# Indirect transfers spread over quarters, bias preparation and residual moved, roots' estimate from ScalarE, last norm in six groups

## The diff under test

- GpSimd waits, ahead of each pair of scatters, until TensorE has the scores of the same quarter. This holds as long as there are scores to compute, so for the first five of nine batches.
- Turning and folding the value bias moves from quarters 1, 2 and 5 to quarters 6, 7 and 8.
- VectorE's integer estimate and three Newton steps (12 operations) become Ln and Exp on ScalarE and one Newton step of three operations on VectorE, in the attention stage and in the last norm. ScalarE's table set with both functions is loaded by hand at the start and again before the last norm.
- The residual sum moves from the head of VectorE's quarter 0 to the end of the quarter 3 before it.
- The last norm has groups of 4, 4, 8, 8, 4, 4 tiles for 8, 8, 8, 4, 4, and VectorE measures the next group before it takes the roots of this one.

```diff
-NORM_GROUPS = (8, 8, 8, 4, 4)
+NORM_GROUPS = (4, 4, 8, 8, 4, 4)
-QK_AT, V_AT, SQUARE_AT, VAR_AT, CHAIN_AT, SCALE_AT = 0, 2, 2, 2, 2, 4
+QK_AT, V_AT, SQUARE_AT, VAR_AT, CHAIN_AT, SCALE_AT = 0, 2, 2, 2, 3, 4
-OUT_AT, PROJECT_AT, MOMENTS_AT, ROOT_AT, LN_AT = 18, 19, 21, 22, 24
+OUT_AT, PROJECT_AT, MOMENTS_AT, ROOT_AT, LN_AT = 18, 19, 21, 23, 24
 # TensorE
-                elif q == 1:
+                elif q == 6:
                     turn_bias()
-                elif q == 2:
+                elif q == 7:
                     fold_bias()
 # ScalarE
+            act.preload_act_table_set("natural_log_exp_and_others")
+            def seed_roots(normed, ended):
+                at = columns(normed, ended)
+                if at is None:
+                    return
+                c = slice(*at)
+                if at[1] > 4:
+                    act.wait_ge(head_var, normed + 1)
+                if ended is not None:
+                    act.wait_ge(y_link, 2 * NT * (ended + 1))
+                else:
+                    act.wait_ge(eps_ready, 2)
+                i = next(n_seed)
+                act.activation(chain[:, 0, c], vv[:, c], ACT.Ln, bias=eps[:, 0:1]).then_inc(log_ready, 1)
+                act.wait_ge(log_ready, i)
+                act.activation(chain[:, 1, c], chain[:, 0, c], ACT.Exp, scale=-0.5).then_inc(seeded, 1)
                 elif r == 3:
+                    seed_roots(block_at(q, CHAIN_AT), block_at(q, ROOT_AT))
                     exp_gap(routed_at(q, RANK_AT))
+            act.preload_act_table_set("natural_log_exp_and_others")
+            seed_group(0)
+            for group in range(len(NORM_GROUPS)):
+                seed_group(group + 1)
+                normalise_group(group)
 # VectorE
+            def take_roots(normed, ended):
...
+                dve.wait_ge(seeded, next(n_root))
+                dve.scalar_tensor_tensor(out=t0, in0=yy, scalar=-0.5, in1=yy, op0=ALU.mult, op1=ALU.mult
...
+                dve.scalar_tensor_tensor(out=t1, in0=vv[:, c], scalar=EPS, in1=t0, op0=ALU.add, op1=ALU.mult
...
+                dve.scalar_tensor_tensor(out=yy, in0=t1, scalar=1.5, in1=yy, op0=ALU.add, op1=ALU.mult
...
                 if r == 0:
-                    residual(block_at(q, PROJECT_AT + 1))
                     take_ranks(routed_at(q, PLACE_AT))
...
                     variances(block_at(q, VAR_AT))
-                    begin_rsqrt(block_at(q, CHAIN_AT), block_at(q, ROOT_AT))
...
                     combine(block_at(q, MAXT_AT - 1))
-                    end_rsqrt(block_at(q, CHAIN_AT + 1), block_at(q, ROOT_AT + 1))
+                    take_roots(block_at(q, CHAIN_AT), block_at(q, ROOT_AT))
                     lay_out(block_at(q, LAY_AT))
+                    residual(block_at(q, PROJECT_AT))
                     combine_weights(routed_at(q, RANK_AT))
-                elif q == 1:
+                elif q == 6:
                     take_bias()
-                elif q == 5:
+                elif q == 8:
                     add_folded()
...
+            measure(0)
+            for group in range(len(NORM_GROUPS)):
+                measure(group + 1)
+                take_group_roots(group)
 # GpSimd
                     ends = nt * TOPK if q == QUARTERS - 1 else min(2 * j + 2, nt * TOPK)
+                    u = group_at(q, SCORE_AT)
+                    if u is not None:
+                        pool.wait_ge(scores_pe, NG * u[0] + u[1] + 1)
                     for c in range(2 * j, ends):
```

More of the change, by code:

```diff
@@ L164, in decoder_block @@
         within, beyond, none = sb("within", [P, 2]), sb("beyond", [P, 2]), sb("none", [P, 1])
+        eps = sb("eps", [P, 2])
         cs = sb("cs", [P, 2, NT, 2, D])
@@ L228, in decoder_block @@
         stats = sb("stats", [P, 8, 6])
-        moments = sb("moments", [P, 8, 2])
+        moments = sb("moments", [P, 2, 8, 2])
         ls = sb("ls", [P, 2, 5, 8])
@@ L282, in decoder_block @@
         chain_link, scaled = sem("chain_link"), sem("scaled")
+        eps_ready, log_ready, seeded = sem("eps_ready"), sem("log_ready"), sem("seeded")
         rope_link, summed, roped = sem("rope_link"), sem("summed"), sem("roped")
@@ L305, in decoder_block @@
         halves_in, added = sems("halves_in", len(NORM_GROUPS)), sem("added")
+        moments_ready, tail_log, tail_seeded = sem("moments_ready"), sem("tail_log"), sem("tail_seeded")
         norm_link, norm_ready, normed, out_done = sem("norm_link"), sem("norm_ready"), sem("normed"), sem("out_done")
@@ L347, in await_drained, with columns @@
             eng.wait_ge(drained_by(job), RING[job] // 2 + 1)
+        def columns(normed, ended):
+            lo = 2 if ended is not None else 4
+            hi = 4 + 64 if normed is not None and not crossed(normed) else 4
+            return (lo, hi) if hi > lo else None
         def tile_rows(n, t):
@@ L953, in square @@
                                ACT.Square, scale=float(D) ** -0.5).then_inc(squared, 1)
+            n_seed = counting(1)
+            def seed_roots(normed, ended):
[13 more added lines that the diff above has]
+                act.activation(chain[:, 1, c], chain[:, 0, c], ACT.Exp, scale=-0.5).then_inc(seeded, 1)
             def normalise(n):
@@ L1015, in _, with seed_group, normalise_group @@
                 gelu(j)
-            for group, n in enumerate(NORM_GROUPS):
+            def seed_group(group):
+                if group >= len(NORM_GROUPS):
+                    return
+                n = NORM_GROUPS[group]
+                act.wait_ge(moments_ready, group + 1)
+                yy, t0 = ls[:, group % 2, 1, 0:n], ls[:, group % 2, 2, 0:n]
+                act.activation(t0, moments[:, group % 2, 0:n, 1], ACT.Ln, bias=eps[:, 1:2]).then_inc(tail_log, 1)
+                act.wait_ge(tail_log, group + 1)
+                act.activation(yy, t0, ACT.Exp, scale=-0.5).then_inc(tail_seeded, 1)
+            def normalise_group(group):
                 act.wait_ge(norm_ready, group + 1)
                 d = halves(group)
-                for i in range(n):
+                for i in range(NORM_GROUPS[group]):
                     ins = act.activation(d[:, 1, i], d[:, 0, i], ACT.Identity, bias=ls[:, group % 2, 4, i:i + 1],
@@ L1047, in _ @@
             dve.memset(none[:], 0.0)
+            dve.memset(eps[:, 0:1], EPS).then_inc(eps_ready, 1)
+            dve.memset(eps[:, 1:2], 4 * EPS).then_inc(eps_ready, 1)
             dve.tensor_reduce(within[:], ident[:].rearrange("p (i b d) -> p b i d", i=GRP, b=2), AX.XY, ALU.add)
@@ L1116, in combine @@
                                   ).then_inc(combined, 1)
[L1118 to L1135, removed]
+            n_root = counting(1)
+            def take_roots(normed, ended):
                 at = columns(normed, ended)
@@ L1139, in begin_rsqrt @@
                 c = slice(*at)
[L1140 to L1145, removed]
+                yy, t0, t1 = chain[:, 1, c], chain[:, 2, c], chain[:, 3, c]
+                dve.wait_ge(seeded, next(n_root))
+                dve.scalar_tensor_tensor(out=t0, in0=yy, scalar=-0.5, in1=yy, op0=ALU.mult, op1=ALU.mult
+                                         ).then_inc(chain_link, 1)
                 dve.wait_ge(chain_link, next(n_chain))
-                dve.tensor_scalar(t0.bitcast(I32), v.bitcast(I32), 1, None, ALU.logical_shift_right
-                                  ).then_inc(chain_link, 1)
+                dve.scalar_tensor_tensor(out=t1, in0=vv[:, c], scalar=EPS, in1=t0, op0=ALU.add, op1=ALU.mult
+                                         ).then_inc(chain_link, 1)
                 dve.wait_ge(chain_link, next(n_chain))
-                dve.tensor_scalar(yy.bitcast(I32), t0.bitcast(I32), -1.0, float(MAGIC), ALU.mult, ALU.add
-                                  ).then_inc(chain_link, 1)
+                dve.scalar_tensor_tensor(out=yy, in0=t1, scalar=1.5, in1=yy, op0=ALU.add, op1=ALU.mult
+                                         ).then_inc(chain_link, 1)
                 dve.wait_ge(chain_link, next(n_chain))
[L1153 to L1161, removed]
                 if ended is not None:
+                    if ended >= 1:
+                        dve.wait_ge(row_ready, ended)
                     dve.scalar_tensor_tensor(out=shift[:], in0=vv[:, 0:2], scalar=-1.0, in1=chain[:, 1, 2:4],
@@ L1476, in _, with measure @@
             n_norm = counting(1)
[L1477 to L1480, removed]
+            def measure(group):
+                if group >= len(NORM_GROUPS):
+                    return
+                n, d = NORM_GROUPS[group], halves(group)
                 dve.wait_ge(halves_in[group], 32)
@@ L1487, in _, with take_group_roots @@
                 dve.wait_ge(norm_link, next(n_norm))
+                if group >= 2:
+                    dve.wait_ge(normed, group - 1)
                 for i in range(n):
-                    ins = dve.bn_aggr(moments[:, i, :], stats[:, i, :])
-                ins.then_inc(norm_link, 1)
```

(18 more changed lines are left out.)

## The computation

```python
x = _layernorm(x + self_attention(x, ...), axis=-1)       # causal; q and k normalised per head (x - m) * rsqrt(v + 1e-5)
x = _layernorm(x + cross_attention(x, ctx_1024, ...), axis=-1)   # rotary embedding of Q and K
x = _layernorm(x + moe(x, router_w, w1, b1, w2, b2), axis=-1)    # top 2 of 8 experts, 512 hidden, gelu
# _layernorm(x) = (x - mean) / sqrt(var + 1e-5)
```

## Where the time went without the edit

| | |
|---|---|
| median of 3 runs | 1257.66 us (1256.6 to 1260.25) |
| the profiled execution | 1263.13 us |
| its span in the profile | 1261.4 us, mean granted clock 0.922 |
| TensorE (PE) busy | 1059.1 us, 84% |
| VectorE (DVE) busy | 806.9 us, 64% |
| ScalarE (ACT) busy | 580.3 us, 46% |
| GpSimd (POOL) busy | 266.1 us, 21% |

### Its profile

One profiled execution on the slowest core, in us unless ns is written; L12 is line 12 of the kernel. 1 busy time (PEld: TensorE's weight loads), 2 busy tenths in 40 slices (PEclk: granted clock), 3 DMA queues, 4 the chain that ended last, 5 costly groups with the idle time before them and its releaser, 6 DMA issues.

```text
span 1261.4 us, 29339 instructions
## 1 busy us (share of the span) xinstructions
PE 1059.1 (84%) x10925; PEld 787.2 (62%) x10925; DVE 806.9 (64%) x1955; ACT 580.3 (46%) x937; POOL 266.1 (21%) x309
## 2 busy tenths in 40 slices
PE   4799999999988999997988899868439999999930
PEld 2465665656666666665656566545329999999920
DVE  3677787777788887776767676655534444444447
ACT  1366666666655565644436354545212222222214
POOL 1034222232222200002020201120422222222210
PEclk8899999999999999999898988888559999999975
DMA  6005635536440001001010100010147676777654
GB/s 260 27 28 176 197 125 175 172 117 206 141 117 28 11 18 44 10 10 45 10 45 10 46 11 23 16 37 2 58 134 213 209 219 210 217 214 212 203 225 195
DMA packets 94650, 139.27 MB, mean 110 GB/s; under 512 B 11217, under 2 KB 68945, under 8 KB 93105
## 3 DMA queue, kind: packets, MB, share of 16 engines
q1 hardware_dynamic: 87888, 114.98, 29.1%
q0 software_dynamic: 6624, 22.42, 4.6%
HBM read 76.56 MB, written 60.29 MB: 108 GB/s over the span
## 4 chain that ended last, share of the span: by engine, by line
PE 67%; DVE 17%; issue 8%; another core or an unknown queue 3%; ACT 2%; SPq 2%; DMA 2%; DVEq 0%; ACTq 0%; POOLq 0%
PE PS L814 10%; PE PS L825 10%; PE PS L551 9%; PE PS L572 8%; PE PS L521 6%; PE PS L629 4%; DVE part L1108 4%; PE PS L625 4%; PE PS L670 3%; PE PS L643 2%; PE PS L696 2%; PE PS L708 1%; PE PS L803 1%; PE PS L528 1%
## 5 line engine op out<-in xcount | busy, mean ns | idle before, releaser
L1108 DVE TENSOR_REDUCE part<-PS 128x6 f32<-128x768 f32 (+1 forms) x256 | 269.9, 1086 | 92.9 <-PE PS L528 59.8
L891 ACT ACTIVATE pT<-PS 128x768 f32<-128x768 f32 (+1 forms) x256 | 220.8, 915 | 111.8 <-PE PS L551 89.2
L551 PE MATMUL PS<-big 32*128 32x256 f32 (+1 forms) x2048 | 136.4, 380 | 21.0 <-issue 15.7
L572 PE MATMUL PS<-pT,vaug 128*32 128x256 f32 (+1 forms) x2048 | 129.3, 371 | 22.4 <-DVE y L1242 16.1
L1567 POOL TENSOR_SCALAR_AFFINE_SELECT pT<-pT 128x512 f32<-128x512 f32 x128 | 81.6, 638 | 311.4 <-ACT pT L891 307.3
L814 PEld LDWEIGHTS PS<-oT,big 128*128 128x128 f32 x1136 | 140.1, 194 | 5.4 <-ACT oT L1002 1.8
L814 PE MATMUL PS<-oT,big 128*128 128x128 f32 x1136 | 140.8, 278 | 1.0 <-ACT oT L1002 1.0
L551 PEld LDWEIGHTS PS<-big 32*128 32x128 f32 x2048 | 98.3, 189 | 65.0 <-issue 63.2
L825 PE MATMUL PS<-w2s,qkn 128*128 x568 | 134.4, 380 | 0.0
L902 ACT ACTIVATE oT<-PS 128x256 f32<-128x256 f32 x128 | 49.0, 383 | 174.9 <-PE PS L572 148.7
L1002 ACT ACTIVATE oT<-PS 128x256 f32<-128x256 f32 x71 | 27.2, 383 | 189.9 <-PE PS L803 189.9
(11 more groups left out here) (169 smaller groups left out, 1646.5 us busy)
## 6 DMA issues: line engine op xcount, KB each, us to landing
big<-w SPq DMA_DIRECT2D x71, 512.0 KB
xs_dram<-zrow SPq DMA_DIRECT2D x24, 1496.0 KB, 9.3
oT<-xs_dram SPq DMA_DIRECT2D x71, 136.0 KB
xin<-xT SPq DMA_DIRECT2D x16, 256.0 KB, 2.8
w2s<-w POOLq DMA_DIRECT2D x1, 4096.0 KB, 15.3
xb<-x SPq DMA_DIRECT2D x16, 256.0 KB, 11.3
xin<-ctxT SPq DMA_DIRECT2D x16, 256.0 KB, 2.8
big<-p_dram SPq DMA_DIRECT2D x4, 1024.0 KB, 7.9
```

The source lines that it names most:

```text
L551: ins = pe.matmul(o, keys, a[r0:r1, 0, g, q0:T], start=True, stop=True)
L572: ins = pe.matmul(o[PADDED * i:PADDED * (i + 1), q0:T], vaug[:, n % 4, kt, head(g, i), :], pT[:, k % 2, i, kt * T:kt * T + T - q0], start= ...
L891: act.activation(pT[:, k % 2, 2 * half:2 * half + 2, 0:wide], src, ACT.Exp).then_inc((exp_a, exp_b)[half], 1)
L1108: dve.tensor_reduce(dst, src, AX.X, ALU.max, negate=True).then_inc((max_a, max_b)[half], 1)
```

## Measured

Run time went down by 5.4%.

| | before | after |
|---|---|---|
| median | 1257.47 us (1256.6 to 1260.25, 4 runs) | 1189.41 us (1184.34 to 1194.94, 4 runs) |
| ratio | | 0.9456, 95% interval 0.9411 to 0.9501 |
| span of the profiled execution | 1261.4 us, granted clock 0.922 | 1182.6 us, granted clock 0.952 |

The change saves 68 us, 5.4%.

The account below looks back on a forecast made before the run. TensorE was taken to bound the attention stage, with short waits for VectorE's maxima, and VectorE the last norm; 20 + 9 + 9.5 + 4 = 42.5 us off 1257.7 us gave 1216 us, 1198 to 1237 us 8 times in 10.

Parts of the forecast that it names:

- GpSimd's strings of transfers: Scatters: five strings of eight indirect transfers are split; each costs some 5 us, 4 expected back: 20 us.
- VectorE's relief: Self-attention, quarter 0: maxima start about 0.7 us late; over 16 blocks up to 11 us, counted as 4 us.
- The term for the last norm: Last norm: 1.6 us saved on five groups, 0.8 us paid for a sixth, first group 2.5 us sooner: 9.5 us.
- the one for the start: Start: TensorE's 8.99 us wait for the last small load goes and the value projection moves up: 9 us.
- "a little" for the clock: Scatters: the clock that falls in each string's hole may add a little to the gain; no size given.
- a short string costs little: Scatters: the delay grows along the string, so a pair in each quarter should cost little.
- fear of ScalarE's queue: Self-attention: ScalarE's in-order queue gets two operations and a wait for VectorE, so 4 us of up to 11 us counted.
- The feared cost on ScalarE: Attention, the strongest contrary case: ScalarE's estimate holds up its exponentials by 1 us in 32 blocks, 32 us lost.

## Review

### Why the prediction was wrong

The forecast was 1216 us (1198 to 1237); 1189.4 us were measured. The direction was right. Of the four terms of its sum two were far too small: the one for GpSimd's strings of transfers (20 us, about 37 us measured), because it left out what TensorE loses at the lower clock, and the one for VectorE's relief (4 us, about 30 us measured), because it took a delay of 0.7 us in 16 blocks and struck most of it off. The term for the last norm was too large, and the one for the start was about right.

**The main cause of the gain: GpSimd's strings of eight indirect transfers, split into four, two and two.** While such a string is issued, ScalarE and VectorE stand still, and then TensorE. With the wait that splits them added alone to the kernel before, the time fell from 1262.2 to 1229.9 us; with it alone taken from the changed kernel, it was 1223.4 us, for the 1186.7 us of a kernel run beside it that has the wait and differs from the changed one only in where the residual is summed. That is 32 and 37 us. The forecast gave this 20 us, 4 us for each of five strings, and "a little" for the clock. Over the ten blocks that hold the five strings the changed kernel took 274.2 us, and 311.2 us with the strings back. Of these 37.0 us 21.6 us were idle time of TensorE, near the 20 us counted. The other 15.4 us were the same 2579 matmuls at a lower clock: TensorE is busy 260.8 us at a mean granted clock of 0.91 against 245.5 us at 0.98. This is the step that failed in this term: the forecast named the fall of the clock and left it out of the sum. In the trace before, the granted clock was 1.00 from 585 to 590 us, and then (window, length, busy us of PE, PEld, DVE, ACT and POOL, granted clock, DMA share, GB/s):

```profile
590.00:595.00 5.00, 1.92 (x11) 1.46 (x10) 0.60 (x3) 0.38 (x1) 4.07 (x5) 0.95 0.31 106
595.00:600.00 5.00, 2.52 (x16) 2.45 (x20) 1.53 (x4) 3.27 (x4) 0.54 (x1) 0.50 0.04 13
600.00:605.00 5.00, 5.00 (x48) 2.62 (x44) 2.95 (x4) 0.38 (x1) 0.00 (x0) 0.53 0.00 2
```

After that it was 1.00 again. TensorE was busy 7.5 us of the ten at 0.50 and 0.53; at the full clock that work would take about half, so an estimate from these rows is 3 to 4 us a string, 15 to 20 us for five. The two levels seen are 0.50 and 1.00, that is 1.2 and 2.4 GHz. By the Trainium skill, "TensorE: Matmul & The Clock Gate", section "What's actually happening", 1.2 and 2.4 GHz are the two states to be seen. The trace agrees, with 0.50 behind this stand-still and 1.00 before it; 0.95 and 0.53 are means of 5 us.

That a short string costs little was right: behind the four the exponentials wait 0.49 us for TensorE where they stood 5.38 us behind eight. But length is not all: in the changed kernel one string of eight and one of twelve transfers remain, at the end of cross-attention, and beside them stands no wait of over 1.5 us that the profile ends with "remote", as it ends the waits of 5.38 us. What holds ScalarE and VectorE up beside the others stays open.

**VectorE's relief.** This term missed by most, 26 us. The change takes the inverse roots' nine small operations a block from VectorE and has ScalarE make the first estimate. The forecast read that the maxima started 0.7 us late in each of 16 blocks, 11 us at most, and counted 4 us of it for fear of ScalarE's queue. With the roots alone put back on VectorE the kernel took 1217.0 us, 30.3 us above that same kernel of 1186.7 us, and 29.8 us by spans against the changed kernel (1212.4 for 1182.6 us). Two things were missed. First, the wait that binds was not the maxima's, and there were long operations among the small ones: VectorE's last Newton steps fell into GpSimd's mask, where a step that takes 0.23 us took 0.70 us and the shift took 1.13 us for 0.16 us. They made the residual late, and TensorE waited 1.07 us in each self-attention block for the bank of PSUM that it empties; block periods of 22.89 and 21.83 us differ by just that. The kernel before shows the same (start, us, engine, line, what, [idle before]):

```profile
162.52 1.34 POOL L1567 TENSOR_SCALAR_AFFINE_SELECT pT<-pT 128x512 f32<-128x512 f32 x2 [4.82 <-ACT pT L891]
162.54 0.70 DVE L1128 SCALAR_TENSOR_TENSOR chain<-chain 128x66 f32<-128x66 f32 x1
...
165.85 0.86 PE L572 MATMUL PS<-pT,vaug 128*32 128x256 f32 x16 [1.07 <-DVE y L1242]
```

The Trainium skill, "GPSIMD Engine Reference", section "1. Specifications", says that GpSimd shares its way into SBUF with VectorE and that VectorE's operations with two SBUF inputs contend for it. The trace agrees: the operations that grew have two inputs in SBUF and ran beside a GpSimd instruction. Second, the forecast counted self-attention only. 16.5 us came between the output projections of blocks 0 and 15 and 7.6 us between those of blocks 15 and 31. Another 4.4 us came before block 0's, but kernels with one and the same start differ there by 3.5 us (79.2 to 82.7 us), so the size of this part is not shown. The feared cost on ScalarE did not show: its Ln and Exp take 0.35 and 0.26 us, and the exponentials behind them start 0.49 us after the last thing that they wait for, as elsewhere.

**The start.** 9 us were forecast from the wait of 8.99 us; that wait was TensorE's for the last small load, ahead of the turning of the value bias. With the bias preparation put back alone, block 0's output projection began at 90.3 us, against 79.2 to 82.7 us in the four kernels that have it moved: 8 to 11 us. The changed kernel's own 80.0 us makes it 10.3 us. About right.

**The last norm.** 9.5 us were forecast, 4.9 us came between the last scatter and the end, and putting the old loops back cost 4.8 us. The first group was added 2.4 us sooner after its load's issue, as forecast (2.5 us). VectorE's part shrank by 4.1 us for the 7 us counted, since it gained waits of 1.25 + 1.60 + 1.60 us for a load and for ScalarE. And 1.6 us were lost behind VectorE's last operation (6.8 us to the end, before 5.1 us), because ScalarE then has two groups of four still to scale. The forecast took the busy times of an engine without a gap and left out what would bind once it got faster.

**The residual's place** brought nothing: with it put back the span was 1182.2 us for 1182.6 us. In both places VectorE comes to it between the same long operations.

The parts measured in this way, 37 + 30 + 10 + 5 us, make 82 us, near the 78.8 us between the two profiled spans, though the first two are measured against a kernel of 1186.7 us and not against the changed one's 1189.4 us. The medians differ by 68 us: the profiled execution before lies 5.7 us above its median, and the one after 5.1 us below.

### What to carry to other kernels

Price a stand-still of TensorE with the matmuls behind it as well as with its own length: find the stretch at 0.50 granted clock in the windows view and count what its matmuls take longer; here that was 15 us on top of 22 us of idle time. Where an engine off the critical path issues a long string of indirect transfers, look whether the others stand still beside it: if they do, a wait on their progress spreads the string, and beside the last strings here, which were not split, they did not. And look in the timeline for operations that take several times their usual duration: they name the engine beside which they should not run, and a chain of small ones can be cheaper on the engine that has room.

### What the runs showed of the hardware

- While GpSimd issues eight indirect transfers 1.27 us apart beside blocks that still compute scores, ScalarE and VectorE go on late with what TensorE has finished. ScalarE's first drain goes on within the string, its exponentials and VectorE's rotation shortly after its end: with the wait taken from the changed kernel, one string ended at 632.12 us (631.15 + 0.97), ScalarE went on at 633.78 us and VectorE, after 6.04 us of standing, at 633.93 us. In another string of the kernel before, the last transfer ended at 846.98 us and ScalarE went on at 847.18 us, after 5.38 us. Behind a string of four, one drain waited 3.56 us, and the rest went on; behind the last of the five the exponentials stood 1.91 us as well. Splitting these strings removed the stand-still, but strings of eight and twelve where no scores are left show none, so it is not the length alone; what holds the engines up is not shown.
- VectorE's operations on 66 columns took 0.70 us beside GpSimd's mask and 0.23 us without, and one on 2 columns 1.13 us for 0.16 us beside GpSimd's addition; both kinds read two inputs from SBUF. The residual sum, which reads one of its inputs from PSUM, did not grow: it took 0.69 us beside the mask in the changed kernel, as elsewhere.
